# One core, convolution and feed-forward experts in one kernel: weight splits spread out, the last pair's steps reordered, the feed-forward's first loads swapped, idle matmuls added

## The chip, the cores and the metric

The kernel runs on one core of a Trainium2 chip. The metric is the device time of one execution in microseconds (us). Three executions of the kernel before are given; one more was profiled. TensorE is called PE below, VectorE DVE, ScalarE ACT, GpSimd POOL and SyncE SP.

## The reference, cut to what matters

Sixteen images of 128 channels and 40x40 pixels go through a convolution block with routed experts, and then each pixel (a token of 128 numbers, 25,600 of them) through a feed-forward block with routed experts.

```python
# convolution block, per image, added to x
y = silu(conv1x1(layernorm_c(x)))            # 64 channels a, 64 channels m
gate = top2(softmax(mean(m) @ W_r.T + b_r))  # 4 experts, two per image
moe = sum(gate[e] * silu(conv3x3(m, W_exp[e])) for e in top2)
x = x + silu(conv1x1(concat(a, m, moe)))
# feed-forward block, per token t, added to t
n = layernorm(t)
w = softmax(top2(n @ Wg + bg))               # 8 experts, two per token
t = t + sum(w[e] * (gelu(n @ W1[e] + b1[e]) @ W2[e] + b2[e]) for e in top2)
```

## The kernel before, in words

There are two stages, separated by a meeting of four engines on the semaphore `end1` (PE, ACT and DVE each add one, and PE, ACT, DVE and POOL wait for three).

**Stage 1** goes over 8 pairs of images (i = 0 to 7), each cut into 5 groups (g = 0 to 4) of 5 token tiles of 128. Each engine runs its own straight list of steps (i, g), in step with the others by semaphores. In a step PE makes two thirds of the 3x3 convolution of group g (`conv`), possibly a `rank`, then the token rows and gate logits of group g-1 (`rows_and_logits`), the last third, the second 1x1 convolution (`cv2`) and the first one of a group seven steps on (`cv1`). DVE makes `residual` of group g-1 (the sum z + x, without which PE's `rows_and_logits` can't start), `tiles2` (statistics of the new rows, from `xr`), and at fixed places of some steps the chain for a whole pair: `stats2` or `both_stats` (14 or 15 small dependent operations), `choose` (some 20 more: the two best experts of each token, ending in `cnt`), and `number`, which turns PE's `rank` (a running count of tokens per expert) into `idx`, the row at which each token is to lie. ACT copies PE's rows into `xr` (`x1_rows`, line 860), normalises them (`norm2`, line 870, 5 operations of 128x128 a group) and makes the tanh for the gates (`g_tanh`). Which step and which place in it these fall on is written by hand in `when` and `norms`; the last pair is cut into four parts (groups 0 and 1; 2; 3; 4), called parts 0 to 3 here.

POOL does two things in stage 1, in one order. `scatters(i)` sends each tile's 128 rows to their places in DRAM (`first_rows`), 25 indirect DMAs a pair, each waiting for that pair's `idx` and for `norm2`. `split_weights(n)`, n = 0 to 15, splits half of one expert's feed-forward weights into a high and a low part: it waits for a load (`w_raw`), makes a copy (line 547) and a subtraction (line 549) of 128x512 elements, and stores both; the load of the next but one is issued behind it. Before the change, splits 0 to 7 come before `scatters(0)` and splits 8 to 15 right after it. `xr` has two buffers: `x1_rows` of pair i waits for the scatters of pair i-2, group by group (`scat`).

**Stage 2** makes two passes (f = 0, 1: each token's first and second expert) over 56 tiles of 512 rows sorted by expert. Per tile SP loads 520 KB of rows (`xg`) and, where the expert changes, 1026 KB of weights (`wset`, four buffers). PE transposes the rows (`turn`), ACT and DVE split them into high and low (`xh`, `xl`), PE makes `hidden` (12 matmuls of 512 columns), ACT the gelu, both split again, PE makes `output` (12 matmuls) and turns back, and POOL scatters the result rows. The second pass can start only when all scatters of the first have landed. Before the first tile SP waits for the tables of tiles made by DVE (`entries`, `table_ok`), issues the weights of tiles 0 and 1, then waits for the last scatters of stage 1, then fetches the rows of tiles 0 and 1.

Of the kernel before, what the change touches and what calls it, by code (L numbers as in the profile page):

```python
# [18 lines left out]
EC, EF = 4, 8  # L19
# [3 lines left out]
NP = B // 2  # L23
# [59 lines left out]
def build(nc, x, xc, wcv1, bcv1, wr, br, wexp, bexp, wcv2, bcv2, wg, bg, wffn, out):  # L83
    ctx = ExitStack()
    with ctx:
# [185 lines left out]
        LN_STEPS, RT_STEPS = 15, 16  # L271

        LEAD = NG + 2
        PIECES = ((0, 1), (1, 3), (3, NG))

        def ahead(i, u, g, n):
# [4 lines left out]
        def is_pair(i):  # L281
            return 0 <= i < NP
# [30 lines left out]
        def when(i, p):  # L313

            if i == NP - 1:
                at = parts(i)[p][1]
                last = p == len(parts(i)) - 1
                return {"chain": (at, 1), "choose": (at, 2), "rank": (at, 0) if last else (at + 1, 1),
                        "number": (at + 1, 0)}
            if i == NP - 2 and p == 0:  # L320
                return {"chain": (4, 0), "choose": (4, 1), "rank": (5, 0), "number": (6, 0)}
            return {"chain": (5, 1), "choose": (6, 0), "rank": (6, 0), "number": (7, 0)}
# [12 lines left out]
        def norms(i, u, g):  # L335

            found = []
            for j, v, k in ((i, u, g), (i - 1, 1 - u, g + NG)):
                if is_pair(j):
                    at = ({4: (0, 1, 2), 5: (3,)} if j == NP - 1 else {5: (0, 1), 6: (2,), 7: (3, 4)} if j == NP - 2  # L340
                          else {6: (0,), 7: (1, 2), 8: (3, 4)})
                    found += [(j, v, h) for h in at.get(k, ())]
            return found
# [34 lines left out]
        def local(f, t):  # L378
            return t.n - f * NT
# [5 lines left out]
        def _(sp):  # L385
# [69 lines left out]
                sp.dma_start(rows[f][bass.ds(first, TR), :].rearrange("(p j) c -> p j c", j=NJ), blank[:, :, :]  # L455
                             ).then_inc(pad_out[f], 16)

            def load_w(f, t):

                wait(sp, yT_ok, t.n - SW + 1)  # L460
                sp.sem_inc(set_free, 1)
                e = sp.value_load(new[0:1, f, bass.ds(local(f, t), 1)], min_val=0, max_val=2 * EF - 1)
                sp.dma_start(wset[:, t.w:t.w + 1, :].bitcast(F32), w_split[:, bass.ds(e.with_bounds(min_val=0, max_val=EF - 1), 1), :], cond=e < EF
                             ).then_inc(w_set[t.w], 16)

# [4 lines left out]
            def address(f, t):  # L470
                return sp.value_load(table[0:1, f, bass.ds(local(f, t), 1)], min_val=0, max_val=EF * REGION)

            def fetch(f, t, first):
                sp.dma_start(xg[:, t.x, :, :], rows[f][bass.ds(first, TR), :].rearrange("(p j) c -> p j c", j=NJ)
                             ).then_inc(xg_in[t.x], 16)
# [14 lines left out]
            sp.wait_ge(null_out, 32)  # L490
            sp.wait_ge(cv2_ok, NP * NC)
            sp.wait_ge(table_ok, 1)
            load_w(0, Tile(0, 0))
            load_w(0, Tile(0, 1))
            sp.wait_ge(x1_ok, NP * NG)
            sp.wait_ge(xr_act, NP * NG)
            firsts = [address(0, Tile(0, k)) for k in range(2)]
            for u in range(2):
                for g in range(NG):
                    sp.wait_ge(scat[u][g], 16 * TG * (NP // 2))  # L500
            assert 2 * SX <= FULL
            for k in range(2):
                fetch(0, Tile(0, k), firsts[k])
            sp.wait_ge(table_ok, 2)
            rounds(sp, 0, round_)
            sp.wait_ge(table_ok, 3)
# [12 lines left out]
        def _(pool):  # L519
# [42 lines left out]
            def split_range(a, b):  # L562
                for n in range(a, b):
                    split_weights(n)
                    if 1 <= n < 2 * EF - 1:
                        load_raw(n + 1)
# [16 lines left out]
            pool.wait_ge(gates_ok, 1)  # L583
            load_raw(0)
            load_raw(1)
            split_range(0, EF)
            for i in range(NP):
                scatters(i, i % 2)
                if i == 0:
                    split_range(EF, 2 * EF)  # L590
            pool.wait_ge(end1, 3)

            def rows_out(f, t):
# [28 lines left out]
        def _(pe):  # L622
# [90 lines left out]
            def step(i, u, g):  # L713
                i1, u1, g1 = ahead(i, u, g, -1)
                ia, ua, ga = ahead(i, u, g, LEAD)
                ib, ub, gb = ahead(i, u, g, LEAD + 1)
                if is_pair(i):
                    conv(i, u, g, 0)
                    conv(i, u, g, 1)
                for part in due("rank", i, u, g, 1):  # L720
                    rank(*part)
                if is_pair(i1):
                    pe.wait_ge(xn_ok, min(i * NG + g + LEAD + 1, SPREAD * NG))
                    wait(pe, x1_sb, i1 * NG + g1)
                    if g == 2 and SPREAD <= i + 2 < NP:
                        pe.wait_ge(std_ok, i + 2 - SPREAD + 1)
                    rows_and_logits(i1, g1)
                    if g == 1 and SPREAD <= i + 2 < NP:
                        turn_scales(i + 2, u)
                if is_pair(i):  # L730
                    conv(i, u, g, 2)
                if ib < SPREAD:
                    wait(pe, x1_sb, i * NG + g)
                    if g == 1 and SPREAD <= i + 2 < NP:
                        pe.wait_ge(std_ok, i + 2 - SPREAD + 1)
                    spread(ib, ub, gb)
                if g == 3 and is_pair(i + 1):
                    router(i + 1)
                if is_pair(i):
                    cv2(i, u, g, 0)  # L740
                for im in range(2):
                    if is_pair(ia):
                        cv1(ia, ua, ga, im)
                if is_pair(i):
                    cv2(i, u, g, 1)
                for part in due("rank", i, u, g, 0):
                    rank(*part)
# [39 lines left out]
            for i in range(NP):  # L787
                for g in range(NG):
                    if (i, g) != (0, 0):
                        step(i, i % 2, g)  # L790
            step(NP, NP % 2, 0)
            pe.drain().then_inc(end1, 1)


# [51 lines left out]
                        output(f, t, c)  # L846

            for f in range(2):
                turn(f, Tile(0, f * NT))
                rounds(pe, f, round_)  # L850

# [2 lines left out]
        def _(act):  # L854
# [56 lines left out]
            def step(i, u, g):  # L911
                i1, u1, g1 = ahead(i, u, g, -1)
                ia, ua, ga = ahead(i, u, g, LEAD)
                if g == 4 and is_pair(i + 1):
                    r_tanh(i + 1)
                for part in due("number", i, u, g):
                    g_tanh(*part)
                for group in norms(i, u, g):
                    norm2(*group)
                if is_pair(i1):  # L920
                    x1_rows(i1, u1, g1)
                if g == 1 and SPREAD <= i + 2 < NP:
                    scale_rows(i + 2)
                if is_pair(i):
                    s_act(i, u, g, 0)
                    s_act(i, u, g, 1)
                    z_act(i, g, 0)
                for im in range(2):
                    if is_pair(ia):
                        y_act(ia, ua, 2 * ga + im)  # L930
                if is_pair(i):
                    z_act(i, g, 1)
# [76 lines left out]
        def _(dve):  # L1009
# [259 lines left out]
            def body(i, u, g):  # L1269
                i1, u1, g1 = ahead(i, u, g, -1)  # L1270
                ib, ub, gb = ahead(i, u, g, LEAD + 1)
                if is_pair(i1):
                    residual(i1, u1, g1)
                for part in due("number", i, u, g, 0):
                    number(*part)
                if g == 1 and i == 0:
                    stats1(i + 2, u)
                if g == 4 and is_pair(i + 3):
                    tiles1(i + 3, 0, TP // 2)
                if g == 3 and is_pair(i + 1):  # L1280
                    pool_sums(i + 1, 1 - u)
                if g == 4 and is_pair(i + 1):
                    gates(i + 1, 1 - u)
                for part in due("chain", i, u, g, 0):
                    stats2(*part)
                for part in due("choose", i, u, g, 0):
                    choose(*part)
                if is_pair(i1):
                    tiles2(i1, u1, g1)
                if is_pair(ib):  # L1290
                    normed(ib, ub, gb)
                if g == 0 and i == 0:
                    tiles1(2, 0, TP)
                if g == 4 and is_pair(i + 3):
                    tiles1(i + 3, TP // 2, TP)
                if g == 3 and is_pair(i + 1):
                    router(i + 1, 1 - u)
                for j, v, p in due("chain", i, u, g, 1):
                    if shared(j):
                        both_stats(j, v)  # L1300
                    else:
                        stats2(j, v, p)
                for part in due("choose", i, u, g, 1) + due("choose", i, u, g, 2):
                    choose(*part)
# [187 lines left out]
```

## Time and profile before

| | |
|---|---|
| three executions | median 1297.11 us (1296.44 to 1301.54) |
| the profiled execution | 1302.97 us, span of its instructions 1301.2 us |
| busy, share of the span | PE 1182.4 us (91%), DVE 898.1 (69%), POOL 773.1 (59%), ACT 763.0 (59%) |
| mean granted PE clock | 0.953 |

The granted clock is given in shares of the upper level, 2.4 GHz; 0.50 is the lower level, 1.2 GHz. Times inside the profile are us from the start of the span. The first stage takes up to about 528 us, the two passes of the second the rest, with a break in PE's work from 898 to 915 us.

### The profile page before, as it was taken

The numbers are of one execution on the slowest core, as the hardware profiler recorded it, in microseconds if no ns is written. First come the engines' busy times: TensorE is split into PE (matmuls) and PEld (weight loads), VectorE is DVE, ScalarE is ACT, GpSimd is POOL, SyncE is SP. The second block draws the span as 40 slices with busy tenths as digits, with TensorE's granted clock in tenths as the row PEclk, the third lists the DMA queues.
The fourth block names the chain that finished last, engine by engine and source line by source line (L and its number), as shares of the span: only waits on it lengthen the run. The fifth ranks groups of instructions, "written<-read, shape, count | busy, mean of one in ns | idle before, by whom it ended". The sixth has DMA issues, their size and how long they took to land.

```text
span 1301.2 us, 22409 instructions
## 1 busy us (share of the span) xinstructions
PE 1182.4 (91%) x6104; PEld 894.3 (69%) x6104; DVE 898.1 (69%) x2317; ACT 763.0 (59%) x1373; POOL 773.1 (59%) x863
## 2 busy tenths in 40 slices
PE   6699999799999982699999999995899999999994
PEld 5466656466666651588888888884688888888883
DVE  6557576466746767487777777775577777777773
ACT  2135555446556442477777777773577777777772
POOL 0242643776373566077666667767176667666676
PEclk8799999899999995899999999998899999999997
DMA  5754557454341222675858888983796665346770
GB/s 212 259 183 155 170 196 226 140 183 154 111 148 49 95 95 100 260 246 182 294 166 295 293 289 300 324 301 114 257 336 246 238 206 168 122 141 232 281 252 12
DMA packets 92321, 261.22 MB, mean 201 GB/s; under 512 B 37654, under 2 KB 38046, under 8 KB 82518
## 3 DMA queue, kind: packets, MB, share of 16 engines
q1 hardware_dynamic: 59878, 181.12, 42.0%
q0 software_dynamic: 31360, 79.01, 16.6%
q8 instruction: 33, 0.54, 0.2%
q14 instruction: 42, 0.34, 0.1%
q10 hardware_dynamic: 1008, 0.21, 0.1%
HBM read 221.05 MB, written 89.18 MB: 238 GB/s over the span
## 4 chain that ended last, share of the span: by engine, by line
PE 75%; DVE 9%; DMA 5%; POOL 5%; issue 3%; ACT 2%; SPq 0%; DVEq 0%; ACTq 0%; POOLq 0%
PE psM L624 39%; PE psT L624 15%; PE psG L624 13%; PE psK L834 4%; PE psT L811 4%; DMA w_raw<-wffn 3%; POOL first_rows L580 2%; POOL w_raw L549 1%; DVE st L1054 1%; DMA first_rows<-xr,idx 1%; PE psT L637 1%; DMA xt<-x 1%; DVE hl L1420 1%; ACT xr L870 1%; POOL second_rows L603 0%
## 5 line engine op out<-in xcount | busy, mean ns | idle before, releaser
L976 ACT ACTIVATE h<-psM,wset 128x512 f32<-128x512 f32 x448 | 295.7, 686 | 203.6 <-PE psM L624 202.8
L624 PE MATMUL psM<-xh,wset 128*128 128x512 f32 x896 | 365.3, 409 | 4.9 <-DVE xl L1408 4.9
L1420 DVE TENSOR_TENSOR hl<-h,hh 128x1024 fp32r<-128x1024 f32 x224 | 274.5, 1225 | 113.8 <-ACT hh L982 108.9
L603 POOL DMA_INDIRECT second_rows<-xg x224 | 246.2, 1099 | 106.4 <-issue 71.2
L607 POOL DMA_INDIRECT out<-xg x224 | 240.2, 1072 | 108.3 <-issue 71.9
L580 POOL DMA_INDIRECT first_rows<-xr,idx x200 | 201.1, 1005 | 140.1 <-issue 72.0
L624 PE MATMUL psM<-yp,wcur 64*128 64x320 f32 x1440 | 222.5, 450 | 9.6 <-DMA wcur<-wexp 9.6
L624 PEld LDWEIGHTS psM<-xh,wset 128*128 128x128 f32 x896 | 169.8, 190 | 42.4 <-DVE xl L1408 6.5
L624 PEld LDWEIGHTS psM<-yp,wcur 64*128 64x128 f32 x1440 | 135.8, 191 | 77.5 <-issue 31.9
L624 PE MATMUL psT<-hh,wset 128*128 128x512 f32 x448 | 181.9, 407 | 2.1 <-DVE hl L1420 2.1
L624 PE MATMUL psG<-hh,wset 128*128 128x512 f32 x448 | 181.6, 405 | 0.0
L624 PE MATMUL psM<-xl,wset 128*128 128x512 f32 x448 | 177.9, 397 | 0.0
L1416 DVE CAST hh<-h 128x1024 fp32r<-128x1024 f32 x112 | 94.6, 845 | 64.8 <-ACT h L976 62.7
L1427 DVE SCALAR_TENSOR_TENSOR xg<-psK,xg 128x128 f32<-128x128 f32 x448 | 125.2, 343 | 5.0 <-PE psK L834 5.0
L982 ACT ACTIVATE hh<-h 128x1024 fp32r<-128x1024 f32 x112 | 118.7, 1060 | 3.6
L1180 DVE BATCH_NORM_STATS2 st<-xr 128x6 f32<-128x128 f32 x200 | 42.6, 280 | 88.6 <-ACT xr L860 87.7
L811 PE MATMUL psT<-ident,xg 128*128 128x128 f32 x448 | 68.6, 276 | 34.3 <-DMA xg<-first_rows 17.7
L624 PEld LDWEIGHTS psT<-hh,wset 128*128 128x128 f32 x448 | 84.2, 188 | 20.9 <-DVE hl L1420 3.5
L624 PEld LDWEIGHTS psG<-hh,wset 128*128 128x128 f32 x448 | 84.3, 188 | 17.7
L624 PEld LDWEIGHTS psM<-xl,wset 128*128 128x128 f32 x448 | 85.5, 191 | 15.2
L860 ACT ACTIVATE xr<-psT 128x680 f32<-128x680 f32 x40 | 29.5, 737 | 108.4 <-PE psT L624 95.0
L811 PEld LDWEIGHTS psT<-ident,xg 128*128 128x128 f32 x448 | 56.6, 143 | 49.9 <-issue 18.2
(181 smaller groups left out, 1687.6 us busy)
## 6 DMA issues: line engine op xcount, KB each, us to landing
wset<-w_split SPq DMA_DIRECT2D x112, 1026.5 KB
xg<-first_rows SPq DMA_DIRECT2D x56, 520.0 KB, 4.7
xg<-second_rows SPq DMA_DIRECT2D x56, 520.0 KB, 3.8
x0T<-xc SPq DMA_DIRECT2D x40, 320.0 KB, 4.6
xt<-x SPq DMA_DIRECT2D x7, 1600.0 KB, 9.7
scale<-scales SPq DMA_DIRECT2D x25, 320.0 KB, 4.1
first_rows<-blank SPq DMA_DIRECT2D x9, 520.0 KB, 2.9
second_rows<-blank SPq DMA_DIRECT2D x9, 520.0 KB, 7.1
```

Of the source, the lines that this page charges most:

```text
L580: pool.indirect_dma_start(rows[0], bass.IndirectOffsetOnAxis(ap=idx[:, u, t:t + 1], axis=0), xr[:, u, t, 0:ROWW], None).then_inc(scat[u][g ...
L603: pool.indirect_dma_start(rows[1], bass.IndirectOffsetOnAxis(ap=where, axis=0), xg[:, t.x, j, :], None, bounds_check=ROWS - 1, oob_is_err= ...
L607: pool.indirect_dma_start(out, bass.IndirectOffsetOnAxis(ap=where, axis=0), xg[:, t.x, j, X1:X1 + C], None, bounds_check=T - 1, oob_is_err ...
L624: return pe.matmul(o, l, r, start=start, stop=stop)
L811: last = pe.transpose(psX[:, j * 128:(j + 1) * 128], xg[:, t.x, j, XN:XN + C], ident[:, :])
L834: last = pe.transpose(psO[:, j * 128:(j + 1) * 128], yT[:, j * 128:(j + 1) * 128], ident[:, :])
L976: act.activation(h[:, c, :], psM[:, c, :], ACT.Gelu, bias=bias(t, c)).then_inc(h_ok, 1)
L982: act.activation(hh[:, t.two, 2:4, :], h[:, 2:4, :], ACT.Copy).then_inc(ha_ok, 1)
L1180: ins = dve.bn_stats(st2[:, t, :], xr[:, u, t, X1:X1 + C])
L1416: dve.tensor_copy(hh[:, t.two, 0:2, :], h[:, 0:2, :]).then_inc(hd_ok, 1)
L1420: dve.tensor_tensor(hl[:, t.two, a:a + 2, :], h[:, a:a + 2, :], hh[:, t.two, a:a + 2, :].bitcast(F32), ALU.subtract).then_inc(hl_ok, 1)
L1427: dve.scalar_tensor_tensor(row, psK[:, j * C:(j + 1) * C], xg[:, t.x, j, 2 + f:3 + f], row, ALU.mult, ALU.add).then_inc(yo_ok, 1)
```

## The change

Five things are edited. `ALLOT` spreads the splits: 0 to 10 before `scatters(0)`, 11 and 12 after it, 13 and 14 after `scatters(1)`, 15 after `scatters(2)`. In the last pair, part 2 (group 3) has its `choose` moved from the end of step (7, 4) into step (8, 0), behind the `residual` of group 4, its `rank` behind the rows of group 4, and its `number` and `g_tanh` behind the copy and the statistics of these rows. Also in the last pair, `norm2` of groups 0 and 1 moves one step up, and ACT makes that pair's `norm2` ahead of the tanh. SP fetches the rows of feed-forward tiles 0 and 1 ahead of their weights, which are now issued after the last scatters have landed. PE gets 64 matmuls on zeros at the end of stage 1 and 40 matmuls on the identity between the two passes.

```diff
+        ALLOT = (11, 13, 15, 2 * EF)
...
             if i == NP - 1:
                 at = parts(i)[p][1]
                 last = p == len(parts(i)) - 1
-                return {"chain": (at, 1), "choose": (at, 2), "rank": (at, 0) if last else (at + 1, 1),
-                        "number": (at + 1, 0)}
+                late = at == NG - 1
+                return {"chain": (at, 1), "choose": (at + 1, 3) if late else (at, 2),
+                        "rank": (at, 0) if last else (at + 1, 0) if late else (at + 1, 1),
+                        "number": (at + 1, 1) if late else (at + 1, 0)}
...
-                    at = ({4: (0, 1, 2), 5: (3,)} if j == NP - 1 else {5: (0, 1), 6: (2,), 7: (3, 4)} if j == NP - 2
+                    at = ({3: (0, 1), 4: (2,), 5: (3,)} if j == NP - 1 else {5: (0, 1), 6: (2,), 7: (3, 4)} if j == NP - 2
...
-            load_w(0, Tile(0, 0))
-            load_w(0, Tile(0, 1))
             sp.wait_ge(x1_ok, NP * NG)
             sp.wait_ge(xr_act, NP * NG)
             firsts = [address(0, Tile(0, k)) for k in range(2)]
+            sets = [expert(0, Tile(0, k)) for k in range(2)]
             for u in range(2):
                 for g in range(NG):
                     sp.wait_ge(scat[u][g], 16 * TG * (NP // 2))
...
                 fetch(0, Tile(0, k), firsts[k])
+                load_w(0, Tile(0, k), sets[k])
...
-            split_range(0, EF)
+            split_range(0, ALLOT[0])
             for i in range(NP):
                 scatters(i, i % 2)
-                if i == 0:
-                    split_range(EF, 2 * EF)
+                if i + 1 < len(ALLOT):
+                    split_range(ALLOT[i], ALLOT[i + 1])
...
             step(NP, NP % 2, 0)
+            pe.wait_ge(y_ok, NP * NC)
+            for _ in range(64):
+                mm(psM[:, 0, 0:CT], idle[:, 0:128], idle[:, :], True, True)
             pe.drain().then_inc(end1, 1)
...
             for f in range(2):
+                if f == 1:
+                    pe.wait_ge(h_ok, NT * NH)
+                    for _ in range(40):
+                        mm(psM[:, 0, 0:128], ident[:, :], ident[:, :], True, True)
                 turn(f, Tile(0, f * NT))
```

The rest of the diff carries this out: `expert` is the read of a tile's expert number taken out of `load_w`, ACT's step makes `norm2` of the last pair first and has a second place for `g_tanh`, and DVE's `body` has a place for `choose` behind `residual` and one for `number` behind `tiles2`.

## Rows read from the trace of the kernel before

**Rows 1.** Windows: busy us (instructions) per engine, granted clock, DMA share, GB/s.
```profile
260.00:430.00 170.00, 169.88 (x982) 111.11 (x978) 109.23 (x441) 94.91 (x233) 97.66 (x101) 1.00 0.41 131
```
**Rows 2.** Waits from 230 to 260: total us, times, longest.
```profile
ACT xr L860 <- DMA first_rows<-xr,idx: 12.3, 1, 12.3
```
**Rows 3.** Timeline of PE (start, us, operation, idle before): first matmul of four ranks.
```profile
127.31 0.35 PE L624 MATMUL psK<-cnt,before 128*128 128x416 bf16 x1 [0.19 <-DVE cnt L1233]
...
181.83 0.53 PE L624 MATMUL psK<-cnt,before 128*128 128x416 bf16 x1 [2.16 <-DVE cnt L1233]
...
247.13 0.34 PE L624 MATMUL psK<-cnt,before 128*128 128x416 bf16 x1
...
299.17 0.35 PE L624 MATMUL psK<-cnt,before 128*128 128x416 bf16 x1
```
**Rows 4.** Timeline of POOL around the splits and the first scatters.
```profile
109.94 0.20 POOL L571 IOTA xr<- 128x25 int32 x1
133.33 1.05 POOL L580 DMA_INDIRECT first_rows<-xr,idx  x1 [23.19 <-DVEq L1266]
...
166.08 0.62 POOL L547 CAST w_hi<-w_raw 128x512 fp32r<-128x512 f32 x1
...
232.80 1.04 POOL L580 DMA_INDIRECT first_rows<-xr,idx  x1 [0.28 <-POOL xr L571]
```
**Rows 5.** Timeline of DVE: one operation of the chain, pairs 0 and 1.
```profile
114.12 0.24 DVE L1030 TENSOR_TENSOR mv<-st 128x50 f32<-128x50 f32 x1
...
166.00 0.81 DVE L1030 TENSOR_TENSOR mv<-st 128x50 f32<-128x50 f32 x1
...
166.88 1.32 DVE L1032 TENSOR_TENSOR mv<-st 128x50 f32<-128x50 f32 x1
```
**Rows 6.** Timeline of DVE at the end of stage 1.
```profile
488.47 1.07 DVE L1180 BATCH_NORM_STATS2 st<-xr 128x6 f32<-128x128 f32 x5 [4.42 <-ACT xr L860]
...
492.89 0.16 DVE L1047 TENSOR_TENSOR rs<-mv,rs 128x5 f32<-128x5 f32 x1
...
496.70 0.16 DVE L1241 SCALAR_TENSOR_TENSOR gap<-order 128x5 f32<-128x5 f32 x1
...
501.40 1.06 DVE L1180 BATCH_NORM_STATS2 st<-xr 128x6 f32<-128x128 f32 x5 [2.21 <-ACT xr L860]
...
511.59 0.17 DVE L1265 CAST idx<-gk 128x5 uint32<-128x5 f32 x1
```
**Rows 7.** Timeline of ACT in step (7, 4).
```profile
481.95 5.86 ACT L870 ACTIVATE xr<-xr,rs 128x128 f32<-128x128 f32 x15
487.73 0.71 ACT L860 ACTIVATE xr<-psT 128x680 f32<-128x680 f32 x1
```
**Rows 8.** Timeline of PE in step (7, 4).
```profile
482.88 1.40 PE L624 MATMUL psT<-wf,z 128*128 128x136 f32 x10 [0.74 <-DVE z L1174]
```
**Rows 9.** Timeline of POOL: first and last scatter of the last pair, of 25.
```profile
484.78 0.99 POOL L580 DMA_INDIRECT first_rows<-xr,idx  x1 [3.72 <-DVEq L1266]
...
517.29 1.71 POOL L580 DMA_INDIRECT first_rows<-xr,idx  x1 [0.30 <-issue]
```
**Rows 10.** Line 580, all 200 scatters of stage 1: issue to landing.
```profile
DMA to landing us min/median/max: 2.4/2.7/8.0
```
**Rows 11.** The chain that ended last, between the stages: start, us, what.
```profile
517.29 6.36 DMA first_rows<-xr,idx
523.89 3.89 DMA xg<-first_rows
```
**Rows 12.** Timeline of PE: idle matmuls at the start; first `hidden`, last work of pass 0.
```profile
5.19 2.50 PE L624 MATMUL psK<-idle 128*128 128x320 f32 x8
...
530.55 0.80 PE L624 MATMUL psM<-xh,wset 128*128 128x512 f32 x1 [1.55 <-DVE xl L1408]
...
897.55 0.66 PE L834 MATMUL psK<-ident,yT 128*128 128x128 f32 x4 [0.78 <-ACT yT L987]
```
**Rows 13.** Windows (columns of rows 1): start of pass 0, break between passes.
```profile
528.00:533.00 5.00, 3.45 (x10) 2.59 (x11) 0.69 (x1) 1.29 (x2) 0.00 (x0) 0.50 0.99 363
...
902.00:914.80 12.80, 0.00 (x0) 0.00 (x0) 2.43 (x8) 0.00 (x0) 6.39 (x8) 0.50 0.23 61
```

More of the change, by code:

```diff
@@ L456, in region_ends, with expert, load_w @@
                              ).then_inc(pad_out[f], 16)
-            def load_w(f, t):
+            def expert(f, t):
+                return sp.value_load(new[0:1, f, bass.ds(local(f, t), 1)], min_val=0, max_val=2 * EF - 1)
+            def load_w(f, t, e=None):
                 wait(sp, yT_ok, t.n - SW + 1)
                 sp.sem_inc(set_free, 1)
-                e = sp.value_load(new[0:1, f, bass.ds(local(f, t), 1)], min_val=0, max_val=2 * EF - 1)
+                e = expert(f, t) if e is None else e
                 sp.dma_start(wset[:, t.w:t.w + 1, :].bitcast(F32), w_split[:, bass.ds(e.with_bounds(min_val=0, max_val=EF - 1), 1), :], cond=e < EF
@@ L915, in step @@
                     r_tanh(i + 1)
-                for part in due("number", i, u, g):
+                due_now = norms(i, u, g)
+                for j, v, h in due_now:
+                    if j == NP - 1:
+                        norm2(j, v, h)
+                for part in due("number", i, u, g, 0):
                     g_tanh(*part)
-                for group in norms(i, u, g):
-                    norm2(*group)
+                for j, v, h in due_now:
+                    if j < NP - 1:
+                        norm2(j, v, h)
                 if is_pair(i1):
                     x1_rows(i1, u1, g1)
+                for part in due("number", i, u, g, 1):
+                    g_tanh(*part)
                 if g == 1 and SPREAD <= i + 2 < NP:
@@ L1273, in body @@
                     residual(i1, u1, g1)
+                for part in due("choose", i, u, g, 3):
+                    choose(*part)
                 for part in due("number", i, u, g, 0):
@@ L1289, in body @@
                     tiles2(i1, u1, g1)
+                for part in due("number", i, u, g, 1):
+                    number(*part)
                 if is_pair(ib):
```

## The prediction

> **What bounds the kernel now.** I read the busy time by stretch first. In the middle of stage 1 PE is busy without a break at the upper clock level: 169.88 of 170 us [rows 1]. So there whatever PE loses lasts to the end, and whatever it is given back is gained. Then I looked for the places where PE does lose, by the waits in windows and the timeline of each engine. There are three.
>
> The first is at 232 us: ACT's copy of rows (line 860) waits 12.3 us for scatters of an earlier pair [rows 2]. The ranks of successive pairs show the price: pairs 2 to 3 take 52.04 us, pairs 1 to 2 take 65.30 [rows 3]. POOL's list says why. It sat idle 23.19 us before the first scatter of pair 0, and then put eight splits (166.08 to 232.8, 8.3 us each) ahead of pair 1's scatters [rows 4].
>
> The second is the end of stage 1, where DVE's chain of small operations, ACT's norms and POOL's scatters pass the work to and fro [rows 6 to 9], and then the last scatter takes 6.36 us to land and the first fetch 3.89 [rows 11].
>
> The third is the start of each pass, at half clock after PE stood still [rows 13]. The passes themselves keep PE busy and are not touched.
>
> **The splits.** Three more splits go into the idle 23.19 us: from 109.94 at 8.3 us each they end at about 135, against an `idx` at 133.33, so pair 0's scatters start some 2 us later [rows 4]. Queued behind them on POOL are those scatters; who waits for them is line 860 of pair 2, in the step that ends with rank 181.83, so at about 175. The first five are issued and landed by 135 + 5 x 1.31 + 2.7 = 144 (25 take 166.08 - 133.33 = 32.75 us; landing from [rows 10]): 30 us to spare. After that a pair needs 32.75 + at most 2 x 8.3 = 49.4 of POOL's 52 us. Pair 1's scatters then start when its `idx` is ready, 6 us after its rank as in pair 0, near 188, and no longer at 232.8. The 12.3 us wait goes; I take 12 of it.
>
> But the splits are not free for DVE. The same operation of 128x50 takes 0.24 us in pair 0, where POOL is still, and 0.81 and 1.32 in pair 1 while the copy and the subtraction of a split run [rows 5]. That is 0.57 + 1.08 = 1.65 us in one split. The chain from statistics to `cnt` has no slack: PE waits 0.19 us for it in pair 0, with no split inside, and 2.16 us in pair 1, with two inside [rows 3]. So a split inside a chain costs PE about 1.1 us. After the change splits 8 and 9 fall into pair 0's chain (114 to 127), 11 and 12 into pair 1's as two do now, 13 and 14 into pair 2's (its late `cnt` lies under the stall now), and 15 meets pair 3's, because POOL ends its scatters 6 + 33 us after a rank, just when the next chain begins (114.12 is 13.2 us ahead of rank 127.31, so 38.8 after the one before). That is five new meetings: 5 x 1.1 = 5.5, and 0.5 for the time at half clock that such a stop can bring. **Net -6 us**; bounds -12 (no meeting hurts) and 12 - 5 x 1.65 = -3.7. I take the middle since pair 1 shows that mean.
>
> The Trainium skill (GPSIMD Engine Reference, section Specifications) says that POOL shares its SBUF interfaces with VectorE and contends with DVE instructions that have two SBUF inputs. The stretched rows are such two-input operations, so the trace agrees; by the rule taken to its end, with DVE held for both operations of each split, it is the heavier of the rivals below.
>
> **The last pair.** ACT makes fifteen norms in step (7, 4), 5.86 us, and only then the copy at 487.73 [rows 7], though PE's rows were out at 482.88 + 1.40 = 484.28 [rows 8]; DVE idles 4.42 us for that copy [rows 6]. With ten norms a step earlier five are left, 2 us, which can run before 484.28: the copy comes 487.73 - 484.28 = 3.4 us sooner. The ten moved ones lie in ACT's wait for `choose` of part 0; without that cover they would cost 3.9.
>
> Next, DVE. Now: statistics of part 2 end at 493.05, `choose` at 496.86, `residual` and `number` by 499.19, 2.21 us idle for the copy of group 4, statistics from 501.40, `idx` at 511.76 [rows 6]. Afterwards `residual` comes first, so PE's rows and ACT's copy run under the 3.8 us of `choose`, and the 2.21 goes; all else is the same work. 3.4 + 2.2 = 5.6 us sooner. POOL has its own floor: it waited 3.72 us before 484.78, for the norms of group 0 [rows 9], and can now start at 481.06; 24 x 1.31 later its last scatter is issued at 512.5, not 517.29: 4.8. The later of the two counts, and the shift of part 1 is common to both. **-5 us**, between -3 (POOL slowed further) and -5.6.
>
> **The loads.** The last scatter takes 6.36 us to land while 2 MB of weights are loading, the median 2.7 [rows 10, 11]. With the weights behind, SP's fetch comes 3.7 us sooner. What is late next is weight set 0: 520 + 1026 KB at 363 GB/s [rows 13] take 4.3 us, and the fetch shows 3.89 - 520/363 = 2.5 us of fixed time, so it lands 6.7 us after the fetch is issued. The first `hidden` starts 530.55 - 523.89 = 6.66 us after it now [rows 11, 12]. So it just comes in time. Set 1 follows 1.55 MB, 4.3 us, later, under the first `hidden` and the splits behind it. **-3.7 us**; -1.5 if the weights come a little late.
>
> **The idle matmuls.** Eight on 320 columns took 2.50 us, 0.31 each [rows 12], which is the lower level. Sixty-four are 19.8 us there, 9.9 at the upper; starting low and rising, I take 14. The last `number` takes at most the 2.3 us that it and `residual` take at 496.86, so PE's last rank ends near 511.8 - 1.5 - 5.2 = 505 after the shift, and they end at 519; tile 0's rows arrive at 512.5 + 2.7 + 0.2 + 3.9 = 519.3. They fit, and the first `hidden`, busy 3.45 us at 0.50 now [rows 13], would save up to 1.7: **-1.2**, between -1.7 and +5.5 (all at the lower level: 524.8). Between the passes forty matmuls of two instructions each cost like [rows 8], 0.14 an instruction: 80 x 0.14 = 11.2 us, from 898.2 [rows 12] to 909.4. The rows arrive only at 914.8, and after the stop at 898.2 the clock was at the lower level from 902 on [rows 13], 3.8 us later; so it will have fallen again at about 913: **0**, between -1.7 and, at the lower level (22.4 us, to 920.6), +5.8.
>
> **The sum.** -6 - 5 - 3.7 - 1.2 = -15.9, so 1302.97 - 16 = 1287 for an execution like the profiled one. That lies 5.9 us above the median; against the median it is 1297.1 - 16 = **1281 us**.
>
> **The rivals.** Contention without effect: the splits fall between DVE's two-input operations, and the whole 12 us stay. -22, 1275 us. For it: a split may fall on other work of DVE than a chain; against it: the 2.16 us of pair 1. Chance 0.17.
>
> Contention in full: each of the five splits holds DVE for its copy and subtraction, 0.62 [rows 4] + 1.32 = 1.9 us. -12 + 9.7 = -2.3 for the splits, -12.2 in all, 1285 us. Against it: two splits cost pair 1 only 2.16. Chance 0.10.
>
> Idle matmuls in the way: the level stays low under matmuls on zeros and on the identity, or is granted late. 5.7 us late before pass 0 gives -16 + 1.2 + 5.5 = -9.3, 1288 us; before pass 1 too, -3.5, 1293.6. Chance 0.07 each.
>
> Weights late: with the saved landing given back by set 0, the loads bring nothing: -12.3, 1285 us. For it: 6.7 against 6.66 leaves no margin. Chance 0.03 (a part of it lies in the forecast's range).
>
> Slower: POOL's three early splits take so long that line 860 of pair 2 waits as line 860 of pair 3 does now. The place is about 175 us, the margin 30; from 25 + 30 = 55 us for the three each us costs one, and to give back 16 and lose 6.5 takes 78. Eight took 66.7 [rows 4]. Chance 0.03.
>
> **How the numbers follow.** The forecast has 0.53; its own range takes the bounds of its terms, -10 to -20, 1277 to 1287. The range of 1272 to 1291 reaches from all bounds on the good side (-12 - 5.6 - 3.7 - 1.7 - 1.7 = -25) to the idle matmuls in the way once, with some of the other terms short (-6). It leaves out the double overrun and the slower case. About 0.5% (6.5 us) is what a measurement of this kernel tells from no change: faster 0.53 + 0.17 + 0.10 + 0.07 + 0.03 = 0.90, same 0.07, slower 0.03.
>
> **What would show it.** Line 860 has no wait for scatters any more, and successive ranks lie 52 to 55 us apart; PE waits for `cnt` in pairs 0, 1 and 2 by 2 us, in pair 3 by 1, and rows of lines 1030 to 1103 are stretched there. The last `idx` is followed at once by its scatters; they land in under 3 us; the first `hidden` starts near 6.7 us after the fetch and at the upper level. Pass 1 starts at the lower level as now. Wrong would be: a wait of `hidden` for weights, an idle matmul still running when tile 0's rows have landed, or ranks evenly at 52.

## The result and the profile after

| | before | after |
|---|---|---|
| median, same chip | 1299.27 us (1296.44 to 1301.54, 4 runs) | 1287.15 us (1286.34 to 1288.85, 4 runs) |
| the profiled execution | 1302.97 us, span 1301.2 | 1288.85 us, span 1287.0 |
| mean granted PE clock | 0.953 | 0.968 |

The ratio is 0.9905, 95% interval [0.9883, 0.9927]: 12.1 us faster, 0.95%, more than the 0.5% that the prediction took as what a measurement tells from no change. 1287.15 lies inside the predicted range (1272 to 1291) and just outside the forecast's own (1277 to 1287), 6 us above the forecast. Between the two profiled executions the difference is 14.1 us.

Four rows of PE's timeline before (start, us, operation, idle before and who ended it), which the groups ahead do not have: first token rows, rank of pair 5, last rank, `hidden` of tile 1.

```profile
65.15 1.98 PE L624 MATMUL psT<-wf,z 128*128 128x136 f32 x10 [2.15 <-DVE z L1174]
...
402.74 0.34 PE L624 MATMUL psK<-cnt,before 128*128 128x416 bf16 x1
...
509.74 0.26 PE L624 MATMUL psK<-cnt,before 128*128 128x96 bf16 x1 [9.14 <-DVE cnt L1225]
...
536.86 0.50 PE L624 MATMUL psM<-xh,wset 128*128 128x512 f32 x1 [1.50 <-DVE xl L1408]
```

PE's timeline after. Line 860 is now 873, 870 is 883, 580 is 586, 1233 is 1253, 1225 is 1245, 547 and 549 are 553 and 555.

```profile
63.85 2.37 PE L630 MATMUL psT<-wf,z 128*128 128x136 f32 x10 [2.16 <-DVE z L1194]
...
128.76 0.37 PE L630 MATMUL psK<-cnt,before 128*128 128x416 bf16 x1 [2.09 <-DVE cnt L1253]
...
185.15 0.35 PE L630 MATMUL psK<-cnt,before 128*128 128x416 bf16 x1 [2.15 <-DVE cnt L1253]
...
239.57 0.35 PE L630 MATMUL psK<-cnt,before 128*128 128x416 bf16 x1 [2.31 <-DVE cnt L1253]
...
292.89 0.35 PE L630 MATMUL psK<-cnt,before 128*128 128x416 bf16 x1 [1.20 <-DVE cnt L1253]
...
396.44 0.34 PE L630 MATMUL psK<-cnt,before 128*128 128x416 bf16 x1
...
496.88 0.26 PE L630 MATMUL psK<-cnt,before 128*128 128x96 bf16 x1 [9.62 <-DVE cnt L1245]
...
497.15 11.38 PE L630 MATMUL psM<-idle 128*128 128x320 f32 x64
...
511.41 1.09 PE L820 MATMUL psT<-ident,xg 128*128 128x128 f32 x4 [2.88 <-DMA xg<-first_rows]
516.71 0.77 PE L630 MATMUL psM<-xh,wset 128*128 128x512 f32 x1 [4.21 <-DMA wset<-w_split]
...
522.97 0.50 PE L630 MATMUL psM<-xh,wset 128*128 128x512 f32 x1 [0.58 <-DVE xl L1432]
...
884.15 9.10 PE L630 MATMUL psM<-ident 128*128 128x128 f32 x80
900.65 1.12 PE L820 MATMUL psT<-ident,xg 128*128 128x128 f32 x4 [7.40 <-DMA xg<-second_rows]
```

Cut into stretches, these rows and their counterparts [rows 3, 11, 12] say where the time came from:

| stretch of PE's work | before | after | difference | predicted |
|---|---|---|---|---|
| to the first rows of stage 1 (the same code) | 65.15 | 63.85 | -1.3 | |
| to the rank of pair 5 (splits) | 337.59 | 332.59 | -5.0 | -6 |
| to the last rank (last pair) | 107.00 | 100.44 | -6.6 | -5 |
| to the first `hidden` (loads, idle matmuls) | 20.81 | 19.83 | -1.0 | -3.7 |
| to `hidden` of tile 1 (clock at the first tile) | 6.31 | 6.26 | 0 | -1.2 |

The change gives 12.6 us and not 16; 1.3 more of the profiled difference lies ahead of anything that was edited. From there on both executions run alike (-13.89 at `hidden` of tile 1, -14.2 in the span).

Line 873 has no wait for scatters any more; instead PE waits for `cnt` in four pairs, as the rows above show. Why can be read from POOL and DVE side by side. POOL: two subtractions of splits in pair 1's chain, first and last scatter of the last pair.

```profile
171.19 1.27 POOL L555 TENSOR_TENSOR w_raw<-w_raw,w_hi 128x512 fp32r<-128x512 f32 x1
...
178.38 1.37 POOL L555 TENSOR_TENSOR w_raw<-w_raw,w_hi 128x512 fp32r<-128x512 f32 x1
...
473.61 0.99 POOL L586 DMA_INDIRECT first_rows<-xr,idx  x1 [0.28 <-POOL xr L577]
...
504.77 1.48 POOL L586 DMA_INDIRECT first_rows<-xr,idx  x1 [0.30 <-issue]
```

DVE at the same times, and its statistics of the last pair's group 3:

```profile
171.22 1.29 DVE L1033 TENSOR_SCALAR rs<-rs 128x50 int32<-128x50 int32 x1
172.54 0.19 DVE L1035 TENSOR_SCALAR rs<-rs 128x50 int32<-128x50 int32 x1
...
178.26 0.37 DVE L1123 TENSOR_TENSOR gt<-rev,gk 128x200 f32<-128x200 f32 x1
178.66 1.31 DVE L1129 SCALAR_TENSOR_TENSOR gt<-gt 128x200 f32<-128x200 f32 x1
...
478.13 1.07 DVE L1200 BATCH_NORM_STATS2 st<-xr 128x6 f32<-128x128 f32 x5 [0.98 <-ACT xr L873]
```

An operation of DVE that begins just behind POOL's subtraction ends with it or shortly after: 171.22 + 1.29 = 172.51 beside 171.19 + 1.27 = 172.46. Its neighbour of the same shape takes 0.19. So a split's subtraction alone costs the chain about 1 us (1.29 - 0.19 and 1.31 - 0.37).

In the last pair DVE's wait for ACT's copy fell from 4.42 us [rows 6] to 0.98, the predicted 3.4. POOL, which stood idle 3.72 us ahead of the last pair's scatters [rows 9] and 1.96 us more ahead of the last five of them, for `idx`, now goes from pair 6's last scatter into them without a break. At 1.298 us each it issues 25 until 504.77, 7.9 us behind the last rank. It is POOL's list alone that ends the stage now.

The chain between the stages (start, us, what), against [rows 11]:

```profile
504.77 2.98 DMA first_rows<-xr,idx
...
508.78 7.79 DMA wset<-w_split
```

The last scatter lands in 2.98 us and no longer 6.36: the gain that was meant. But the fetch is no longer the last to arrive. Rows of tile 0 are there at 511.4; PE then waits 4.21 us for weight set 0, which takes 7.79 us from its issue to its landing. What that does to the clock stands in windows (us, busy time per engine, granted clock, DMA share, GB/s):

```profile
511.00:512.00 1.00, 0.59 (x3) 0.62 (x4) 0.00 (x0) 0.00 (x0) 0.00 (x0) 0.63 0.87 353
512.00:513.00 1.00, 0.50 (x3) 0.09 (x1) 0.00 (x0) 0.41 (x1) 0.00 (x0) 0.50 1.01 361
...
897.00:898.00 1.00, 0.00 (x0) 0.00 (x0) 0.00 (x0) 0.00 (x0) 0.00 (x0) 0.50 0.00 0
```

The idle matmuls ended at 508.5 and 893.3; the clock was at the lower level from 512 and from 897 on. Both first tiles ran at half clock as before.

### The profile page after: what moved, and what is told of

Same layout as the page of the kernel before. It is cut to its first block, busy times and chain, and to the rows that moved or that the text cites. A ratio compares the mean times of both kernels' runs of the same rounds, so it can differ in the third digit from the quotient of the medians.

```text
span 1287.0 us, 22697 instructions
## 1 busy us (share of the span) xinstructions
PE 1194.3 (93%) x6248; PEld 909.0 (71%) x6248; DVE 900.3 (70%) x2317; ACT 763.1 (59%) x1373; POOL 776.2 (60%) x863
## 4 chain that ended last, share of the span: by engine, by line
PE 80%; DVE 10%; POOL 3%; issue 3%; DMA 2%; ACT 1%; SPq 0%; DVEq 0%; POOLq 0%; ACTq 0%
PE psM L630 43%; PE psT L630 15%; PE psG L630 13%; PE psK L843 4%; PE psT L820 4%; POOL first_rows L586 2%; DVE cnt L1253 1%; DVE st L1074 1%; PE psT L643 1%; DMA wset<-w_split 1%; DVE hl L1444 1%; DMA xt<-x 1%; PE psK L630 1%; POOL second_rows L609 0%; POOL out L613 0%
## 5 line engine op out<-in xcount | busy, mean ns | idle before, releaser
L883 ACT ACTIVATE xr<-xr,rs 128x128 f32<-128x128 f32 x200 | 79.5, 480 | 17.5 <-DVE rs L1066 10.4
L630 PE MATMUL psT<-hl,wset 128*128 128x512 f32 x224 | 88.5, 395 | 0.0
L630 PE MATMUL psG<-hl,wset 128*128 128x512 f32 x224 | 88.4, 395 | 0.0
```

What stands on the lines that cost most here:

```text
L630: return pe.matmul(o, l, r, start=start, stop=stop)
L883: ins = act.activation(xr[:, u, t, XN:XN + C], xr[:, u, t, X1:X1 + C], ACT.Identity, scale=rs2[:, 1, t:t + 1], bias=rs2[:, 3, t:t + 1])
```

## The experiments

All ratios are against the kernel before, run on the same chip. First each part was undone alone.

**Splits undone.**

```diff
-        ALLOT = (11, 13, 15, 2 * EF)
+        ALLOT = (EF, 2 * EF)
```

> The changed kernel with the splits as before (0 to 7, then 8 to 15 behind pair 0's scatters). If the spread splits bring 12 us and lose 7 of them to DVE's chain (waits of PE for cnt of 2.09, 2.31 and 1.20 us in pairs 0, 2 and 3), this is 5 us slower than the changed kernel, 1292; line 873 waits some 12 us for scatters, rank 0 waits 0.2 us and rank 1 2.2. If the splits' full 12 us reached the end and the other edits gave nothing, it is 12 us slower, 1299.

Measured: 1292.55 us, 0.9941 [0.9923, 0.9959]. The one wait is back (waits in a window: total us, times, longest):

```profile
ACT xr L873 <- DMA first_rows<-xr,idx: 11.7, 1, 11.7
```

Its rank of pair 5 comes 336.7 us behind the first rows, against 332.6: the new split order is worth 4 to 5 us (4.1 by this run, 5.0 by the kernel before), the stall less what the meetings of splits and chains cost.

**Last pair undone** (the places of `choose`, `rank`, `number` and the order of `norm2` as before):

```diff
-                late = at == NG - 1
+                late = False
...
-                    at = ({3: (0, 1), 4: (2,), 5: (3,)} if j == NP - 1 else {5: (0, 1), 6: (2,), 7: (3, 4)} if j == NP - 2
+                    at = ({4: (0, 1, 2), 5: (3,)} if j == NP - 1 else {5: (0, 1), 6: (2,), 7: (3, 4)} if j == NP - 2
...
```

> The changed kernel with the last pair as before. If the reordering is worth its 5 to 6 us, this is 1293, the gap between the last scatter of pair 6 and the first of pair 7 is back at 3.7 us, and DVE's statistics of the last two groups wait 4.4 and 2.2 us for ACT's copy. If POOL's scatters set the end alone, only the 3.7 us come back, 1291.

Measured: 1294.22 us, 0.9947 [0.9929, 0.9966]. Timeline of PE, pair 5 and last rank:

```profile
396.48 0.34 PE L630 MATMUL psK<-cnt,before 128*128 128x416 bf16 x1
...
502.63 0.26 PE L630 MATMUL psK<-cnt,before 128*128 128x96 bf16 x1 [9.15 <-DVE cnt L1240]
```

The rank of pair 5 is where it is in the changed kernel (396.44), the last one 5.75 us later. This part is worth 5.7 us; its last scatter is issued 5.4 us later (510.17 against 504.77).

**Loads undone** (both weight sets issued ahead of the last scatters' landing, as before):

```diff
+            load_w(0, Tile(0, 0))
+            load_w(0, Tile(0, 1))
             sp.wait_ge(x1_ok, NP * NG)
...
                 fetch(0, Tile(0, k), firsts[k])
-                load_w(0, Tile(0, k), sets[k])
```

> The changed kernel with the two weight sets issued ahead of the last scatters' landing, as before. If the loads bring 1.4 us net (fetch 3.4 earlier, first hidden matmul held 2.1 longer by its weights), this is 1.4 us slower, within noise by time; in the trace the last scatter lands after 6 us and hidden waits for no weights. If weights behind rows are a loss, it is faster by up to 2; if a full gain, slower by 3.5.

Measured: 1289.83 us, 0.9934 [0.991, 0.9958]. Its chain:

```profile
503.20 6.71 DMA first_rows<-xr,idx
...
510.16 3.32 DMA xg<-first_rows
```

The late landing is back, there is no wait for weights, and the first `hidden` stands at 516.25, 20.59 us behind the last rank (495.66), against 19.83. So the swap brings 0.8 us by these two traces. That is not shown: the kernel with the splits undone, whose loads are in the new order, has 20.54 us there, and the ratios (0.9934 and 0.9905, 3.8 us apart, with intervals as wide) neither confirm nor exclude a gain.

**Idle matmuls left out.**

```diff
-            pe.wait_ge(y_ok, NP * NC)
-            for _ in range(64):
-                mm(psM[:, 0, 0:CT], idle[:, 0:128], idle[:, :], True, True)
...
-                    for _ in range(40):
-                        mm(psM[:, 0, 0:128], ident[:, :], ident[:, :], True, True)
```

> The changed kernel without the 64 and the 40 idle matmuls. If they end too early to hold the clock (64 ended 8.2 us before the first hidden matmul, 40 ended 7.4 us before the rows), this takes the same 1287 within 1 us, and first hidden matmuls run at 0.50 in both. If they still help, it is 1 to 3 us slower.

Measured: 1287.52 us, 0.9916 [0.9889, 0.9943]. First `hidden` 19.47 us behind the last rank (514.35 and 494.88), with a wait of 3.91 us for the weights; 19.83 with the matmuls. `hidden` of tile 1 follows 6.27 us later, 6.26 with them. No gain of theirs shows.

**Splits moved off the chains.** Splits 0 to 7 stand ahead of the first scatters, and 8 to 15 go two by two inside the scatters of pairs 0 to 3:

```diff
-        ALLOT = (11, 13, 15, 2 * EF)
+        ALLOT = (0, 1)
...
+                    if g in ALLOT and first_split < 2 * EF:
+                        split_range(first_split + ALLOT.index(g), first_split + ALLOT.index(g) + 1)
...
-            split_range(0, ALLOT[0])
+            split_range(0, EF)
             for i in range(NP):
-                scatters(i, i % 2)
-                if i + 1 < len(ALLOT):
-                    split_range(ALLOT[i], ALLOT[i + 1])
+                scatters(i, i % 2, EF + 2 * i)
```

> Splits 0 to 7 stand before the first scatters as in the kernel before, and splits 8 to 15 go two by two inside the scatters of pairs 0 to 3, behind the scatters of group 0 and of group 1. POOL's scatters of a pair begin some 6 us after its rank and the chain of the next pair some 39 us after it, so the two splits lie at about 12 to 36 us after a rank, on DVE's other work. If a split costs by meeting a chain, PE waits for cnt by 0.2 us in every pair (in the changed kernel 2.09, 2.15, 2.31 and 1.20, and about 0.5 of half clock behind each), the ranks lie 51.8 to 52 apart from the first on, line 873 still has no wait, and the kernel is 7 to 10 us faster than the changed one: 1277 to 1280. Rival: a split costs the same wherever it stands, since DVE's delay is carried along to the chain; then the ranks stay 53 to 56 apart in pairs 0 to 3 and the time is the changed kernel's, about 1287. Also possible: the splits delay the scatters so that line 873 waits; then one stall of several us.

Measured: 1277.08 us, 0.9832 [0.9815, 0.9849], some 10 us faster than the changed kernel (0.9905). PE's ranks:

```profile
123.06 0.35 PE L630 MATMUL psK<-cnt,before 128*128 128x416 bf16 x1 [0.18 <-DVE cnt L1253]
...
175.06 0.35 PE L630 MATMUL psK<-cnt,before 128*128 128x416 bf16 x1
...
227.03 0.35 PE L630 MATMUL psK<-cnt,before 128*128 128x416 bf16 x1
...
382.75 0.34 PE L630 MATMUL psK<-cnt,before 128*128 128x416 bf16 x1
```

They lie 52.0 us apart from the first on: the same eight splits cost nothing there. One of them stands on POOL at 146.53 (copy) to 148.50 (end of the subtraction); DVE's timeline has there, and much later without any split:

```profile
145.60 2.41 DVE L1074 BATCH_NORM_STATS2 st<-xt 128x6 f32<-128x128 f32 x12
...
301.54 2.41 DVE L1074 BATCH_NORM_STATS2 st<-xt 128x6 f32<-128x128 f32 x12
```

These statistics take 2.41 us with or without the split. So what decides is which of DVE's operations a split meets, and the rival (the same cost wherever a split stands) has fallen.

**Splits without their arithmetic.**

```diff
-                pool.tensor_copy(w_hi[:, u, :], w_raw[:, u, :]).then_inc(hi_ok, 1)
+                c = HID if n < EF else 1
+                pool.tensor_copy(w_hi[:, u, 0:c], w_raw[:, u, 0:c]).then_inc(hi_ok, 1)
...
-                pool.tensor_tensor(w_raw[:, u, :].bitcast(F32R), w_raw[:, u, :], w_hi[:, u, :].bitcast(F32),
+                pool.tensor_tensor(w_raw[:, u, 0:c].bitcast(F32R), w_raw[:, u, 0:c], w_hi[:, u, 0:c].bitcast(F32),
...
```

> The changed kernel with the copy and the subtraction of splits 8 to 15 cut to one column of 512; their loads, stores and places stay (the low and high parts of those weights are not made, so the outputs of the second stage are other numbers). If PE's waits for cnt come from POOL's elementwise operations holding DVE, they fall from 2.09, 2.15, 2.31 and 1.20 to 0.2 each, and the last rank comes 7 to 10 us earlier after the first. Rival: the waits come from the splits' DMA traffic or from the chain's own length; then they stay at about 2 us and the distances stay at 53 to 56.

Measured: 1277.59 us, 0.9833 [0.9809, 0.9858].

```profile
125.42 0.35 PE L631 MATMUL psK<-cnt,before 128*128 128x416 bf16 x1 [0.19 <-DVE cnt L1254]
...
177.37 0.35 PE L631 MATMUL psK<-cnt,before 128*128 128x416 bf16 x1
...
384.82 0.34 PE L631 MATMUL psK<-cnt,before 128*128 128x416 bf16 x1
```

With the splits at the changed kernel's places and all their DMAs, but without the two 128x512 operations, the waits are gone and the ranks lie 51.95 us apart. It is POOL's arithmetic, not its transfers.

**More idle matmuls.**

```diff
-            for _ in range(64):
+            for _ in range(96):
...
-                    for _ in range(40):
+                    for _ in range(70):
```

> The changed kernel with 96 idle matmuls instead of 64 ahead of pass 0 and 70 instead of 40 between the passes. At 0.155 us (upper level) and 0.2275 us each they end near 513.5 (tile 0's rows land at 511.35 and the weights at 516.5, so its turn is late by 2 us and the first hidden is not) and near 900.1 (rows at 900.65). If only their early end keeps the matmuls of the changed kernel from helping, the granted clock is 1.00 when the first tile of a pass starts, and each pass start saves 1 to 1.7 us: 2 to 3.4 us faster than the changed kernel, 1284 to 1285. Rival: the clock drops at the first hidden all the same, or the late turn delays the first hidden; then no gain, or up to 2 us lost.

Measured: 1285.83 us, 0.9889 [0.9871, 0.9908]. Windows at both pass starts:

```profile
516.00:518.00 2.00, 0.00 (x0) 0.00 (x0) 0.69 (x1) 0.43 (x1) 0.00 (x0) 1.00 0.96 356
518.00:520.00 2.00, 1.55 (x7) 1.26 (x8) 0.00 (x0) 0.57 (x1) 0.00 (x0) 1.00 0.96 398
...
902.00:904.00 2.00, 0.67 (x3) 0.59 (x4) 0.69 (x1) 0.55 (x1) 0.00 (x0) 1.00 0.96 353
```

The clock holds. `hidden` of tile 1 follows that of tile 0 by 5.01 us (518.45 to 523.46) instead of 6.26, and in pass 1 the second tile comes 1.6 us sooner; the first `hidden` is 0.7 later behind the last rank (20.54 us; the kernel with the splits undone, which has 64 and the same loads, has 20.54 too). That makes 2.1 us by the trace, the lower end of what was expected; the medians can't tell it from nothing.

**Set 1 held back**, then **the rows of tile 1 too**:

```diff
                 fetch(0, Tile(0, k), firsts[k])
+                if k == 1:
+                    sp.wait_ge(w_set[0], 16)
                 load_w(0, Tile(0, k), sets[k])
```
```diff
                 load_w(0, Tile(0, k), sets[k])
+                if k == 0:
+                    sp.wait_ge(w_set[0], 16)
```

> The changed kernel with SP waiting for weight set 0 to land before it issues set 1 (the order is then rows 0, set 0, rows 1, wait, set 1, rows 2). If set 0 lands late because the transfers behind it share the engines with it, it lands 6 to 6.5 us after its issue and not 7.79, and the first hidden comes 1.3 to 1.8 us earlier (7 after the fetch and not 8.7): 1 to 2 us faster, if set 1 isn't then late for tile 1. Rival: set 0 takes 7.8 us by itself; then nothing changes at the first hidden, and set 1, a landing later, may delay the second tile by up to 2 us.

> The changed kernel with SP waiting for weight set 0 to land before it fetches the rows of tile 1 (the order is then rows 0, set 0, wait, rows 1, set 1). Holding back set 1 alone left set 0 at 7.54 us after its issue (7.79 in the changed kernel). By bytes, rows 0 and set 0 take (520 + 1026) / 363 = 4.3 us and the fixed 2.5, 6.8 after the first fetch, and with the rows of tile 1 among them 8.2. If it is those rows that set 0 shares the engines with, it now lands 6 us after its issue and the first hidden starts about 7 us after the fetch (8.7 in the changed kernel), and the kernel is 1 to 1.7 us faster, unless the rows of tile 1 come late for it. Rival: set 0 takes 7.5 us even alone, by its own queue; then the first hidden stays at 8.4 to 8.7 and nothing is gained, or the rows of tile 1 cost some us.

Measured: 1289.82 us, 0.9919 [0.9897, 0.9941], set 0 in 7.54 us; and 1289.94 us, 0.993 [0.9906, 0.9955], set 0 in 8.20 us, with nothing issued behind it. The last stretch of the second kernel's load, in windows:

```profile
511.00:512.00 1.00, 0.78 (x4) 0.37 (x2) 0.00 (x0) 0.13 (x1) 0.00 (x0) 0.50 0.97 328
512.00:513.00 1.00, 0.00 (x0) 0.00 (x0) 0.42 (x1) 0.47 (x1) 0.00 (x0) 0.50 0.53 222
513.00:514.00 1.00, 0.00 (x0) 0.00 (x0) 0.27 (x1) 0.00 (x0) 0.00 (x0) 0.50 0.02 8
514.00:515.00 1.00, 0.00 (x0) 0.00 (x0) 0.00 (x0) 0.00 (x0) 0.00 (x0) 0.50 0.06 25
515.00:516.00 1.00, 0.00 (x0) 0.00 (x0) 0.00 (x0) 0.00 (x0) 0.00 (x0) 0.50 0.06 25
```

By the trace's DMA records 120 of the set's 128 packets are in by 513.2, ahead of the 507.28 + 6.8 = 514.1 of the sum by bytes; then a DMA share of 0.06, one engine of sixteen, moves 25 GB/s until 516, and the set counts as landed only with it. In both the rival was right: the transfers behind set 0 are not what makes it late.

**Set 0 alone ahead of the scatters' landing.**

```diff
+            load_w(0, Tile(0, 0))
             sp.wait_ge(x1_ok, NP * NG)
...
-                load_w(0, Tile(0, k), sets[k])
+                if k == 1:
+                    load_w(0, Tile(0, k), sets[k])
```

> The changed kernel with weight set 0 alone issued ahead of the last scatters' landing as before the change; rows 0 and 1 and then set 1 are issued behind it. 1 MB in flight and not 2: the last scatter should land in 3 to 5 us (2.98 in the changed kernel, 6.71 with both sets), so the fetch is issued up to 2 us later after the last rank than 11.1, and the first hidden starts 6 to 6.6 us behind the fetch, without a wait for weights: about 18 us after the last rank, against 19.8 in the changed kernel and 20.6 with both sets early; 1 to 2 us faster than the changed kernel. Rival: one set holds the scatters as long as two do (6.7 us); then the first hidden is at 20 to 20.6 and nothing is gained.

Measured: 1291.53 us, 0.9928 [0.9903, 0.9953].

```profile
507.25 6.42 DMA first_rows<-xr,idx
...
513.91 3.24 DMA xg<-first_rows
```

One set holds up the last scatter as long as two (6.42 and 6.71 us; with none in flight it landed in 2.62 to 3.45 in eleven profiles); the first `hidden` is 20.22 us behind the last rank. The rival was right.

**The best of both**: the splits inside the scatters (diff above), with 88 and 70 idle matmuls, then with 98 and 70.

```diff
-            for _ in range(64):
+            for _ in range(88):
...
-                    for _ in range(40):
+                    for _ in range(70):
```

> The splits inside the scatters (two behind groups 0 and 1 of pairs 0 to 3), with 88 idle matmuls ahead of pass 0 and 70 between the passes, which end about 1 us behind the landing of tile 0's rows and shortly ahead of those of pass 1. Both gains add: 10.8 us for the splits and 2 for the clock, 1274 to 1276. Rival: 88 end too early for the clock to last until the first hidden, or the 88 delay it; then 1277 as with the splits alone.

> The kernel of the run before with 98 idle matmuls ahead of pass 0 instead of 88. With 88 they ended 5.4 us ahead of the first hidden's end of waiting, the turn of tile 0 ended at 501.7, and the clock fell to 0.50 at 503.9, 1.1 us before the first hidden (504.98), which ran at the lower level. Ten more (0.16 each) end and put the turn 1.6 us later, at about 503.3, so the clock should last to about 505.5 and the first hidden and the splits behind it run at 1.00: hidden of tile 1 comes 5.0 and not 6.26 us behind that of tile 0, 1 us faster, 1274.5 to 1275.5. Rival: the later turn makes the first hidden late by as much; then no change at 1276.

In the trace the 88 ended 4.2 us ahead of the first `hidden`, not the 5.4 that the second expectation has. Measured: 1276.11 us, 0.982 [0.98, 0.984]; and 1276.66 us, 0.9818 [0.98, 0.9837]. With 88 the clock at the first `hidden` (504.98) was lost, in the first fence; with 98 it held, in the second:

```profile
504.00:505.00 1.00, 0.03 (x1) 0.06 (x1) 0.00 (x0) 0.00 (x0) 0.00 (x0) 0.50 0.93 378
```
```profile
505.00:506.00 1.00, 0.51 (x2) 0.49 (x3) 0.19 (x1) 0.00 (x0) 0.00 (x0) 1.00 1.02 392
```

`hidden` of tile 1 then stood 24.73 us behind the last rank instead of 25.96, as expected, but this execution lost the clock in the first tile of pass 1 (0.62 from 890 to 891), with the same 70 matmuls that held it in the run before. The medians are the same. Both are 11 us faster than the changed kernel, nearly all of it by the splits' places.

## Why the prediction was right in part, and which step failed

**The splits: right in the mechanism; that the sum is close is in part luck, as two errors nearly cancel.** -5.0 us where -6 was forecast. Line 860's wait went, and pairs 0 to 3 wait for `cnt` by 2.09, 2.15, 2.31 and 1.20 us, as foretold pair by pair: 7.75 - 2.35 = 5.4 us more (5.5 predicted). But the stall had cost 65.30 - 52.04 = 13.3 us between ranks [rows 3], not 12: PE itself stood 9.5 and ran slower behind it. And the splits on the chains cost 8.3 us (2.75, 1.87, 2.38 and 1.28 in the stretches that end with the ranks of pairs 0 to 3), not 6. What the sum had too small is what comes beside the waits for `cnt`. `residual` stands behind the held operations in DVE's list, so PE's waits for `z` grew by 1.0, which the sum had at nothing. And half clock behind the stop at 128.76 cost 1.6, where 0.5 was taken. Windows: the first 4 us behind that rank, then from rank to rank, pairs 0 to 1 and 2 to 3:

```profile
128.76:132.76 4.00, 4.00 (x16) 2.40 (x18) 3.78 (x11) 3.88 (x11) 1.24 (x3) 0.57 0.69 211
...
128.76:185.15 56.39, 53.60 (x297) 34.67 (x298) 38.00 (x139) 29.65 (x73) 37.60 (x45) 0.97 0.66 214
...
239.57:292.89 53.32, 51.97 (x298) 33.84 (x298) 36.58 (x139) 29.66 (x73) 29.11 (x30) 1.00 0.46 146
```

The same 297 or 298 matmuls take 53.60 us of PE behind the stop at 128.76 and 51.97 where the clock stayed up. This is nearly all of pair 1's 1.87, a pair with no new meeting; behind the stops of pairs 1 to 3 the clock stayed at 1.00. So the five meetings themselves cost 2.75 + 2.38 + 1.28 = 6.4 us, 1.3 each. The 8.3 lies nearer to the 9.7 of "contention in full" than the 6 did, but not by that rival's mechanism: in pair 0 a split's copy held an operation of DVE 0.63 us instead of 0.21 and its subtraction the next one 1.31 instead of 0.21, 1.5 and not 1.9. What decides between that rival and "without effect" is where the splits stand.

The Trainium skill (SBUF — State Buffer, section Who interferes with whom) says that the port pair that GpSimd and VectorE share is an exclusive lock, held for a whole instruction, so that the later one waits in full; operations with two SBUF inputs and `tensor_scalar` may need it. The trace agrees: 1.29 and 1.31 us on DVE beside 1.27 and 1.37 on POOL, and none on the statistics.

**The last pair: right, its size a little low.** -5.7 us by the run that undoes it, -6.6 between the profiles, -5 forecast with -5.6 as the end of its bound. The copy's 3.4 us came out exactly. POOL's floor was right in kind: POOL's list decides. But it gained more than the 4.8 us given to it: its last scatter now follows the rank of pair 5 by 108.33 us, 114.55 before, 6.2 less (5.4 against the run that undoes it). It starts 4.9 sooner, and the wait of 1.96 inside it, which the prediction left out, has gone too.

**The loads: this step failed.** The prediction had set 0 land 6.7 us behind the fetch, against the 6.66 at which the first `hidden` could start ("So it just comes in time"), and took -3.7. The last scatter did land early (2.98 us), and the fetch came 3.4 us sooner for it; but set 0 landed 8.6 us behind the fetch (507.99 to 516.57), and at most -0.8 to -1 remained. The sum by bytes at 363 GB/s describes the bulk, not the last packets: with set 1 held back, set 0 took 7.54 us from its issue, with nothing at all behind it 8.20. Once it took 6.03 (the kernel with the splits inside the scatters), which is what the bytes say. In that load the longest of the 128 packets that began first behind its issue took 866 ns; in the ten others of this order, which took 7.38 to 8.20 us, 1101 to 2374. So the lateness goes with single slow packets; why they are slow is open. The rival "weights late" is what happened, and it had been given 0.03 although its text said that 6.7 against 6.66 leaves no margin. That its -12.3 is near the -12.6 measured is luck: the splits and the idle matmuls brought less than that rival has, the last pair and the loads more.

**The idle matmuls before pass 0: this step failed too.** They did raise the clock, but they took 11.4 us and not 14 and were over at 508.5, not just ahead of the rows but 2.8 us before them (511.35). The level fell between 511 and 512, before PE began to wait for weights; that wait, until 516.7, came on top. 0 instead of -1.2. When there were enough of them the 1.25 us came.

**Between the passes: right.** 80 instructions took 9.10 us (11.2 predicted), the clock fell at 897 and rows came at 900.65: 0.

**The base.** The prediction took 16 us off the median of three runs, 1297.1. With more runs the kernel before has 1299 to 1301, and the change gives 12: 1287. So of the 6 us by which the forecast of 1281 was short, 2 are the base and 4 the change.

## What to carry to other kernels

When work is spread over another engine's gaps, look at which of its neighbour's operations lie in the gap, not only at whether the engine is idle: a split in a chain of small operations cost 1.3 us, 1.7 with the half clock that came after, and nothing on DVE's other work. When a wait is shortened, give what arrives next its own spread of landing times, not one sum; in a sum of estimates, 6.7 against 6.66 is a coin's toss. Idle matmuls help only if they last up to the work that is to profit, so first find out what that work waits for.

## What the runs showed of the hardware

A subtraction of 128x512 on GpSimd holds up an operation of VectorE that begins behind it until its own end (1.29 to 1.31 us instead of 0.19 to 0.37), those with one tensor and a scalar as well; twelve BATCH_NORM_STATS2 across a split took 2.41 us, the same as without.

A load of 1026 KB of whose 128 packets 120 were in after 5.1 us landed after 8.20: in the trace's DMA records one packet took 2374 ns (the median is 311), and seven more followed it one by one.

Matmuls on zeros and on the identity count as work for the granted clock: 64 on zeros from 497.15 on raised it from 0.50 to 1.00 at 501, and 140 instructions on the identity held it at 1.00 up to the first tile of pass 1 in one kernel (1.00 from 902 to 904), though not in another (0.62 from 890 to 891).

The first token rows of stage 1 lay between 62.54 and 65.95 us in fourteen profiles of kernels whose code up to there is the same. Differences of 1 to 3 us between two profiles are first to be sought there.
